# An adaLN block of delta-memory attention and FP4 FFN: a ring of three projection batches, and two additions moved to GpSimd

### What is the reference?

```python
mod = (silu(c) @ wmod).reshape(4, 6, 1, -1)            # sa, ca, ga, sb, cb, gb
h = layernorm(x) * (1 + ca) + sa
q, k, v = l2norm(heads(h @ Wq)), l2norm(heads(h @ Wk)), heads(h @ Wv)
beta, fast, slow = sigmoid(h @ Wb), sigmoid(h @ Wfd + bfd), sigmoid(h @ Wsd + bsd)
k_beta = k * beta
flux = clip(sigmoid(silu(k_beta @ Wtf1 + btf1) @ Wtf2 + btf2), 0.01, 0.99)
cs = cumsum(log(decay + 1e-6), axis=-1)                # for fast and for slow
w = exp(cs[:, :, -1:] - cs)                            # weight of a token: all later decays
M = einsum('bhld,bhle->bhde', k_beta * w, v * beta) / (w.sum(axis=2) + 1e-6)
o = alpha * (q @ M_fast) + (1 - alpha) * (q @ M_slow)  # alpha = 0.5 + 0.3 * flux
x = x + ga * (o @ Wo)
h = layernorm(x) * (1 + cb) + sb
x = x + gb * fp4_linear(silu(fp4_linear(h, w_gate)) * fp4_linear(h, w_up), w_down)
```

### What was edited?

- The ring of projections holds three batches instead of two, and the four lists of steps are written anew.
- `GC`, the sums of the later tiles' log decays: before, TensorE added them up with one matmul for each distance of tiles, eight in all per batch. Now GpSimd forms suffix sums over the tiles in place with three additions (distances 1, 2, 4), and TensorE takes two matmuls. A ninth constant, `trile`, is built for it.
- `GE` and `GF`, the sum of the weights: before, eight matmuls of 32 columns added into one; now one matmul of 256 columns, and VectorE adds up the eight parts with one reduction.
- `L1`: the shift of the second norm was added on VectorE at the head of `Q`; now GpSimd adds it, right behind the multiplication.
- The load of batch 0 is two transfers, each with its semaphore, and batch 1 is loaded ahead of the small tables and of the FFN's weights.
- The variance's epsilon is a third column beside mean and variance, and a reduction over two columns takes the place of an addition of a constant.

```diff
-    KRING = 2
+    KRING = 3
...
-            sp.dma_start(x_all[:, 0], x_v[0]).then_inc(S["x0"], 16)
+            for k in range(2):
+                sp.dma_start(x_all[:, 0, 4 * k:4 * k + 4], x_v[0][:, 4 * k:4 * k + 4]).then_inc(S["x0" if k == 0 else "x0b"], 16)
...
+            def GC(b):                                        # GpSimd
+                pool.wait_ge(S["lf"], b + 1)
+                for k, d in enumerate((1, 2, 4)):
+                    if k:
+                        pool.wait_ge(S["sfx"], 3 * b + k)
+                    g.tensor_tensor(lf[:, 0:T - d, :], lf[:, 0:T - d, :], lf[:, d:T, :], ALU.add).then_inc(S["sfx"], 1)
...
             def L1(i):                                        # GpSimd
...
+                pool.wait_ge(S["u"], i + 1)
+                h2 = q_x[:, (i + Q_NORM) % 2, QF0:QCOLS].rearrange("p (t d) -> p t d", t=2)
+                g.tensor_tensor(h2, h2, mb[:, b, 1, :].unsqueeze(1).to_broadcast([P, 2, D]), ALU.add).then_inc(S["h2"], 1)
...
             def GF(b):                                        # VectorE
-                v.tensor_scalar(rt1[:, :], t[:, 0:2 * H], 1e-6, 1.0 / FLUX_GAIN, ALU.add, ALU.mult).then_inc(S["g_free"], 1)
+                v.tensor_reduce(ws[:, :], t[:, 0:T * 2 * H].rearrange("p (t c) -> p c t", t=T), axis=AX.X, op=ALU.add)\
+                    .then_inc(S["g_free"], 1)
                 dve.wait_ge(S["g_free"], slot_g[("TOT", b)] + 1)
+                v.tensor_scalar(rt1[:, :], ws[:, :], 1e-6, 1.0 / FLUX_GAIN, ALU.add, ALU.mult).then_inc(S["rt1"], 1)
...
             def Q(s):                                         # VectorE
                 if s - Q_NORM < PAIRS:
-                    h2 = q_x[:, r, QF0:QCOLS].rearrange("p (t d) -> p t d", t=2)
-                    dve.wait_ge(S["u"], s - Q_NORM + 1)
-                    v.tensor_tensor(h2, h2, mb[:, (s - Q_NORM) // NP_, 1, :].unsqueeze(1).to_broadcast([P, 2, D]),
-                                    ALU.add).then_inc(S["h2"], 1)
                     dve.wait_ge(S["h2"], s - Q_NORM + 1)
...
             def GC(b):                                        # TensorE
-                pe.wait_ge(S["lf"], b + 1)
+                pe.wait_ge(S["sfx"], 3 * b + 3)
                 t = bank_g(("TRI", b))[:, 0:T * 2 * H].rearrange("p (t c) -> p t c", t=T)
                 te.matmul(t, tri[:, :], lf[:, :, :], start=True, stop=False)
-                for d in range(1, T):
-                    last = te.matmul(t[:, 0:T - d, :], ones[:, :], lf[:, d:T, :], start=False, stop=(d == T - 1))
-                last.then_inc(S["g_full"], 1)
+                te.matmul(t[:, 0:T - 1, :], trile[:, :], lf[:, 1:T, :], start=False, stop=True).then_inc(S["g_full"], 1)
 
             def GE(b):                                        # TensorE
-                for n in range(T):
-                    last = te.matmul(t, ones[:, :], wexp[:, n, :], start=(n == 0), stop=(n == T - 1))
-                last.then_inc(S["g_full"], 1)
+                te.matmul(bank_g(("TOT", b))[:, 0:T * 2 * H], ones[:, :], wexp[:, :, :].rearrange("p t c -> p (t c)"),
+                          start=True, stop=True).then_inc(S["g_full"], 1)
...
-                v.tensor_scalar(veb[:, r, :], mvb[:, r, :, 1], 1e-5, None, ALU.add).then_inc(S["veb"], 1)
+                v.tensor_reduce(veb[:, r, :], mvb[:, r, :, 1:3], axis=AX.X, op=ALU.add).then_inc(S["veb"], 1)
```

More of the change, by code:

```diff
@@ L59 @@
     "gpsimd": """
[L60 to L64, removed]
@@ L65 @@
-        O3:15 QO:17 QR:18 L1:15 QO:18 QR:19 GH:3 QO:19 QR:20 QO:20 QR:21 QO:21""",
-    "scalar": """
[L67 to L76, removed]
@@ L77 @@
-    "vector": """
[L78 to L86, removed]
@@ L87 @@
-    "tensor": """
[L88 to L97, removed]
+        P0:0 P0:1 P0:2 GO:0 GC:0 GB:0 GE:0 V0:0 V1:0 V2:0 P0:3 V3:0 GF:0 GO:1 GC:1 GB:1 W2:0 GE:1 V0:1 V1:1 V2:1
@@ new lines @@
+        O3:0 GF:1 V3:1 O3:1 L1:0 GC:2 QR:4 L1:1 O3:2 QO:4 GB:2 QR:5 O3:3 GE:2 V0:2 V1:2 V2:2 L1:2 QO:5 W3:0 GO:2
+        V3:2 GF:2 QR:6 O3:4 GB:3 L1:3 QO:6 O3:5 GC:3 L1:4 QR:7 GH:0 GE:3 QR:8 QO:7 O3:6 V0:3 L1:5 QO:8 V1:3 L1:6
+        QR:9 V2:3 V3:3 QR:10 QO:9 O3:7 O3:8 GF:3 L1:7 QO:10 GO:3 QR:11 O3:9 GH:1 L1:8 QO:11 QR:12 L1:9 O3:10
+        QO:12 L1:10 QR:13 O3:11 QR:14 QO:13 L1:11 QO:14 O3:12 QR:15 O3:13 L1:12 O3:14 QO:15 GH:2 L1:13 QR:16
+        QR:17 QO:16 O3:15 QO:17 L1:14 L1:15 QR:18 QR:19 QO:18 GH:3 QO:19 QR:20 QR:21 QO:20 QO:21""",
@@ new lines @@
+    "scalar": """
+        setup:0 KW:0 PX:0 PX:1 PX:2 PP:0 PP:1 PX:3 PP:2 PX:4 PP:3 PX:5 MB:0 PX:6 XN:8 PP:4 PP:5 GA:0 XN:9 PX:7
+        PP:6 PX:8 GD:0 GS:0 XN:10 PP:7 PX:9 XN:11 PP:8 PX:10 W1:0 PP:9 GE:0 GA:1 PX:11 PP:10 GG:0 XN:12 PP:11
+        GD:1 GS:1 O2:0 PX:12 XN:13 XN:14 O2:1 GE:1 PP:12 GA:2 L1:0 O2:2 PX:13 L1:1 PX:14 O2:3 XN:15 QA:4 GG:1
+        PP:13 GD:2 W3:0 GS:2 L1:2 QA:5 PX:15 N4:0 PP:14 PP:15 L1:3 F1:0 GE:2 O2:4 N4:1 GA:3 QA:6 O2:5 GS:3 O2:6
+        F1:1 N4:2 L1:4 F3:0 F1:2 GG:2 QA:7 O2:7 GD:3 QA:8 F4:0 N4:3 L1:5 F1:3 O2:8 F3:1 L1:6 N4:4 F1:4 F3:2 QA:9
+        F4:1 QA:10 GE:3 O2:9 N4:5 L1:7 F1:5 F4:2 N4:6 L1:8 QA:11 F1:6 O2:10 GG:3 F3:3 L1:9 N4:7 QA:12 F3:4 F4:3
+        F1:7 L1:10 O2:11 F3:5 N4:8 F1:8 QA:13 O2:12 F3:6 QA:14 F4:4 N4:9 L1:11 O2:13 F1:9 O2:14 L1:12 F4:5 QA:15
+        N4:10 F4:6 F3:7 L1:13 F1:10 N4:11 F1:11 QA:16 F4:7 F3:8 O2:15 F3:9 QA:17 F4:8 L1:14 N4:12 F3:10 F1:12
+        N4:13 L1:15 F1:13 QA:18 F4:9 F3:11 QA:19 F4:10 F4:11 N4:14 F1:14 N4:15 F1:15 F3:12 QA:20 F3:13 QA:21
+        F4:12 F4:13 F3:14 F4:14 F3:15 F4:15""",
@@ new lines @@
+    "vector": """
+        P0:0 MV:0 XN:0 XN:1 XN:2 XN:3 P0:1 PP:0 XN:4 XN:5 PP:1 P0:2 PP:2 XN:6 GA:0 P0:3 PP:3 W0:0 GB:0 XN:7 GK:0
+        PP:4 W1:0 PP:5 GE:0 PP:6 PP:7 GA:1 GF:0 W2:0 GB:1 PP:8 PP:9 GY:0 GG:0 GK:1 PP:10 GA:2 O1:0 O1:1 GE:1
+        O1:2 PP:11 O3:0 GF:1 GB:2 O3:1 L1:0 O1:3 GY:1 L1:1 GG:1 Q:4 O3:2 PP:12 QT:4 GK:2 Q:5 O3:3 GF:2 L1:2 GE:2
+        O1:4 QT:5 PP:13 PP:14 L1:3 O1:5 PP:15 F1:0 GA:3 Q:6 GB:3 O3:4 GK:3 O1:6 L1:4 QT:6 O3:5 F1:1 GY:2 GG:2
+        Q:7 L1:5 F1:2 Q:8 O1:7 QT:7 O1:8 O3:6 GE:3 QT:8 GF:3 F1:3 L1:6 Q:9 O3:7 F1:4 Q:10 QT:9 O1:9 O3:8 GY:3
+        L1:7 QT:10 F1:5 Q:11 L1:8 GG:3 O3:9 O1:10 QT:11 F1:6 Q:12 L1:9 O1:11 O1:12 O3:10 QT:12 L1:10 F1:7 Q:13
+        O3:11 F1:8 Q:14 QT:13 L1:11 O1:13 O1:14 O3:12 QT:14 F1:9 Q:15 L1:12 O3:13 O3:14 QT:15 L1:13 L1:14 O1:15
+        F1:10 Q:16 F1:11 Q:17 QT:16 O3:15 QT:17 L1:15 F1:12 Q:18 F1:13 Q:19 QT:18 QT:19 F1:14 Q:20 F1:15 Q:21
+        QT:20 QT:21""",
@@ new lines @@
+    "tensor": """
+        setup:0 KW:0 PX:0 PX:1 PX:2 PP:0 PP:1 PX:3 PP:2 PX:4 PP:3 PX:5 MB:0 PX:6 PP:4 PP:5 PX:7 PP:6 PX:8 GC:0
+        PP:7 PX:9 GE:0 PP:8 PX:10 PP:9 V0:0 V1:0 PX:11 V2:0 PP:10 V3:0 GG:0 PP:11 GC:1 O1:0 O1:1 O2:0 PX:12 O1:2
+        O2:1 PP:12 O3:0 O3:1 GE:1 O1:3 V0:1 O2:2 V1:1 PX:13 V2:1 PX:14 V3:1 O3:2 O2:3 GG:1 PP:13 GC:2 O3:3 W3:0
+        GE:2 O1:4 PX:15 O1:5 N4:0 PP:14 PP:15 F1:0 O2:4 N4:1 O2:5 V0:2 O3:4 O1:6 V1:2 V2:2 O3:5 O2:6 F1:1 V3:2
+        N4:2 F3:0 F1:2 O1:7 GG:2 O1:8 O2:7 O3:6 GC:3 F4:0 GE:3 N4:3 F1:3 O2:8 F3:1 V0:3 N4:4 O3:7 F1:4 F3:2 V1:3
+        O1:9 V2:3 F4:1 O3:8 V3:3 O2:9 N4:5 F1:5 F4:2 O3:9 N4:6 O1:10 F1:6 O2:10 GG:3 F3:3 O1:11 N4:7 F3:4 O1:12
+        O3:10 F4:3 F1:7 O2:11 F3:5 N4:8 O3:11 F1:8 O1:13 O2:12 F3:6 O1:14 F4:4 O3:12 N4:9 O2:13 F1:9 O2:14 O3:13
+        F4:5 O3:14 O1:15 N4:10 F4:6 F3:7 F1:10 N4:11 F1:11 F4:7 F3:8 O2:15 F3:9 O3:15 F4:8 N4:12 F3:10 F1:12
+        N4:13 F1:13 F4:9 F3:11 F4:10 F4:11 N4:14 F1:14 N4:15 F1:15 F3:12 F3:13 F4:12 F4:13 F3:14 F4:14 F3:15
+        F4:15""",
@@ L148, in adaln_block_kernel @@
         st6 = sb("st6", [P, NB, T, 6])
-        mv = sb("mv", [P, NB, T, 2])
+        mv = sb("mv", [P, NB, T, 3])
         ve = sb("ve", [P, NB, T])
@@ L157, in adaln_block_kernel @@
         ones = sb("ones", [P, P])
+        trile = sb("trile", [P, P])
+        ws = sb("ws", [P, 2 * H])
         mask = sb("mask", [P, H, DK])
@@ L216, in adaln_block_kernel @@
         st6b = sb("st6b", [P, 2, 2, 6])
-        mvb = sb("mvb", [P, 2, 2, 2])
+        mvb = sb("mvb", [P, 2, 2, 3])
         veb = sb("veb", [P, 2, 2])
@@ L258, in adaln_block_kernel @@
                     slot[(f, i)] = len(slot)
-        declare("x0", "wmod", "w", "wsm", "wo", "wraw0", "wffn", "a_free", "out", "pool_c", "const", "w_am", "w_s",
+        declare("x0", "x0b", "wmod", "w", "wsm", "wo", "wraw0", "wffn", "a_free", "out", "pool_c", "const", "w_am", "w_s",
                 "w_q", "w_hq", "wd0", "ve", "rstd", "nmr", "kb", "hmid", "hin0", "hin", "lf", "g_free",
@@ L264, in adaln_block_kernel @@
                 "eg1", "eg", "lnss", "rn", "lg", "hz", "al0", "yt", "nmrb", "bias0", "scB", "xn0", "w_rs",
-                "w_t", "bn", "mv", "nmean", "cf", "rt", "mrt", "coef", "bnb", "mvb", "h2", "w_sp", "x1",
+                "w_t", "bn", "mv", "nmean", "cf", "rt", "rt1", "mrt", "sfx", "coef", "bnb", "mvb", "eps", "h2", "w_sp", "x1",
                 "x2", "x3", "q_am", "q_sp", "q_rs", "q_r", "q_A", "q_t", "q_q", "q_o")
@@ L297, in _ @@
```

(48 more changed lines are left out.)

### Where does the old version spend its time?

How to read it: one execution, slowest core, us unless ns; L and a number is a source line. 1 busy time by engine, 2 the same in 40 slices (tenths; PEclk the granted TensorE clock), 3 DMA queues, 4 the chain that set the end, 5 groups by cost and what they waited for, 6 DMA issues and landing times.

```text
span 236.0 us, 3611 instructions
## 1 busy us (share of the span) xinstructions
PE 198.1 (84%) x1028; PEld 146.2 (62%) x1028; DVE 180.8 (77%) x442; ACT 148.1 (63%) x330; POOL 136.4 (58%) x153
## 2 busy tenths in 40 slices
PE   0898199998999899697499999999988868569984
PEld 0543195455966587355368887876786647357873
DVE  2549945989687787988979999898998989547730
ACT  2278737799999978655885757445537535543442
POOL 6301137608793595988484797865575395475240
PEclk9999779999999999999979999999999999958999
DMA  6590000000000000000000000010001000000011
GB/s 194 123 249 1 0 0 4 0 0 0 4 1 0 0 1 3 0 0 0 1 0 3 22 22 4 0 46 0 3 22 46 3 22 22 22 3 21 26 44 44
DMA packets 11340, 5.66 MB, mean 24 GB/s; under 512 B 1653, under 2 KB 11193, under 8 KB 11321
## 3 DMA queue, kind: packets, MB, share of 16 engines
q1 hardware_dynamic: 11008, 5.31, 8.2%
q10 hardware_dynamic: 312, 0.13, 0.2%
HBM read 3.34 MB, written 2.10 MB: 23 GB/s over the span
## 4 chain that ended last, share of the span: by engine, by line
PE 24%; issue 10%; DVE 9%; POOL 8%; ACT 3%; POOLq 1%; DVEq 0%; ACTq 0%
PE pv L1098 5%; POOL q_o L450 5%; PE pa L1096 5%; PE pv L1060 3%; DVE q_x L909 2%; POOL q_r L438 2%; DVE q_am L893 2%; PE pa L1087 2%; PE pa L1119 2%; PE pg L1045 2%; PE pa L1107 2%; DVE q_r L912 1%; PE pv L1079 1%; ACT q_A L639 1%; PE pa L1069 1%
## 5 line engine op out<-in xcount | busy, mean ns | idle before, releaser
L450 POOL TENSOR_TENSOR q_o<-q_r,q_sp 128x960 f32<-128x960 f32 (+2 forms) x18 | 30.6, 1698 | 20.3 <-DVE q_r L912 15.4
L438 POOL TENSOR_TENSOR q_r<-q_x,q_rs 128x960 f32<-128x960 f32 (+2 forms) x18 | 29.7, 1652 | 15.3 <-DVE q_rs L901 15.3
L1022 PE MATMUL pa<-wcat,hT 128*128 128x496 f32 x64 | 29.6, 587 | 0.6 <-ACT hqT L645 0.5
L1096 PE MATMUL pa<-guT,hqT 128*128 128x352 f32 x64 | 26.0, 490 | 1.2 <-ACT hqT L645 1.1
L1119 PE MATMUL pa<-wdg,fqT 128*128 128x128 f32 x192 | 26.7, 275 | 0.0
L654 ACT ACTIVATE sgl<-pa 128x352 f32<-128x352 f32 x32 | 14.6, 463 | 18.4 <-PE pa L1096 16.1
L909 DVE SCALAR_TENSOR_TENSOR q_x<-q_A,q_r 128x960 f32<-128x960 f32 (+2 forms) x18 | 18.7, 1037 | 9.2 <-ACT q_A L639 9.0
L1098 PE MATMUL pv<-guT,hqT 128*128 128x352 f32 x64 | 25.1, 475 | 0.4 <-DVE oc L850 0.3
L1119 PEld LDWEIGHTS pa<-wdg,fqT 128*128 128x128 f32 x192 | 24.0, 192 | 0.0
L923 DVE TENSOR_TENSOR q_x<-sgl,pv 128x352 f32<-128x352 f32 x32 | 15.9, 516 | 7.2 <-PE pv L1098 6.1
L406 POOL TENSOR_TENSOR vs<-kvg,cw 128x256 f32<-128x256 f32 x32 | 19.2, 627 | 2.6 <-DVE cw L808 2.6
(11 more groups left out here) (144 smaller groups left out, 477.0 us busy)
## 6 DMA issues: line engine op xcount, KB each, us to landing
x_all<-in_L_attn_x_dram SPq DMA_DIRECT2D x4, 512.0 KB, 6.4
out_dram<-x_all SPq DMA_DIRECT2D x16, 128.0 KB, 1.8
wmod_sb<-in_L_wmod_dram SPq DMA_DIRECT2D x1, 384.0 KB, 4.5
wraw<-in_L_ffn_w_down_dram SPq DMA_DIRECT2D x1, 176.0 KB, 4.4
wraw<-in_L_ffn_w_gate_dram SPq DMA_DIRECT2D x1, 128.0 KB, 3.4
wraw<-in_L_ffn_w_up_dram SPq DMA_DIRECT2D x1, 128.0 KB, 3.0
wcat<-in_L_attn_Wq_dram ACTq DMA_DIRECT2D x1, 64.0 KB, 3.5
wcat<-in_L_attn_Wk_dram ACTq DMA_DIRECT2D x1, 64.0 KB, 4.4
```

Source lines behind the costliest of these rows:

```text
L438: g.tensor_tensor(blocks(q_r[:, s % 2, c]), blocks(q_x[:, s % 2, c]), spread(q_rs[:, s % 2, n]), ALU.mult)\
L450: g.tensor_tensor(blocks(q_o[:, s % 2, c]), blocks(q_r[:, s % 2, c]), spread(q_sp[:, s % 2, n]), ALU.mult)\
L1022: te.matmul(bank_a(("PP%d" % k, i))[:, 0:NCAT], hT[:, b, 2 * j + k, :], wcat[:, :], start=True, stop=True).then_inc(S["a_full"], 1)
L1096: te.matmul(bank_a(("G%d" % k, i))[:, 0:I], lhs, guT[:, 0, :], start=True, stop=True)\
```

### How fast was the old version?

| | |
|---|---|
| median of 3 runs | 239.03 us (237.57 to 239.46) |
| the profiled execution's own time | 237.73 us |
| its span | 236.0 us |
| TensorE (PE) busy | 198.1 us, 84% |
| VectorE (DVE) busy | 180.8 us, 77% |
| ScalarE (ACT) busy | 148.1 us, 63% |
| GpSimd (POOL) busy | 136.4 us, 58% |
| mean granted TensorE clock | 0.964 |

### Did it help?

Change in run time: -6.6%.

The kernel after takes 222.61 us (222.36 to 222.84, 4 runs) against 238.3 us before (237.4 to 239.46) on the same chip: 0.934 of the time, 95% interval 0.929 to 0.939. Some 15.7 us went, about twice the forecast, and just beyond the forecast's range.

What follows compares the result with a forecast made beforehand. VectorE was taken to bound the kernel where the change acts. 5.5 (VectorE) + 1.5 (TensorE) + 2 (ring and loads) - 1.5 (tail), about 7.5 us off 239.0, gave 231.5 us, range 223 to 239 us.

Steps and rivals of the forecast that it cites:

- That work taken from VectorE comes off the time nearly whole: 180 to 200 us: VectorE bounds, busy 18.22 of 20 us, so what leaves it shortens the time nearly whole.
- The shift at 7.5 us, by 468 ns each: Second norm: VectorE loses the shift, sixteen additions of 468 ns, 7.5 us in all.
- VectorE's net saving of 5.5 us: VectorE: the lost shift less the added reductions of the weights' sums, about 5.5 us net.
- The reduction of the weights' sums: VectorE gets four reductions from PSUM, estimated at 0.4 to 0.6 us each, about 2 us.
- The epsilon column: Variance's epsilon as a column: should change next to nothing.
- One to two us from TensorE: Two summing groups lose about 11 us; not the steady bound, so 1 to 2 us counted, where gates hold up memory.
- Two us from ring and loads: Start: earlier loads and third batch fill idle time and bring the second norm's work forward, 2 us.
- No term for the new lists: Gain counted only for earlier loads and third batch, 2 us; the new order named only as starving TensorE if slower.
- GpSimd's extra step on the chain of the slots: Slower case: 0.7 us in sixteen rounding slots on their chain, TensorE starved at the end, about 244 us; chance 0.13 for slower.
- One to two us given back in the tail: Tail, 200 to 215 us: no engine full, second norm on the last chain; longer GpSimd step costs 1 to 2 us.

### Why the forecast had the direction and missed the size

**The main cause.** The 15.7 us come from the new order of the steps and the moved operations together; neither makes them alone. With the operations moved but lists, ring and loads of before, the kernel took 242.8 us (1.021 of before). With new lists, ring and loads but every operation where it had been, it took 237.4 us (0.994). Both together take 222.6 us (0.934). The traces show how the two need each other. With new lists, ring and loads alone, VectorE's idle time between the first and the last rounding slot fell from 23.3 to 16.8 us, but its work there rose from 129.5 to 132.7 us, since operations that GpSimd holds up were held up longer: the shift took 13.2 us instead of 7.5, the addition of the epsilon 7.8 instead of 5.9. Moving the operations then took 13.0 us of work out of the slots at the same idle time, and the slots became 13.2 us shorter. How much of the 6.6% belongs to the order and how much to the operations depends on which is put in first, so it has no one answer. An order written for the operations as they were before was not tried.

**What failed.** The forecast added up its parts as if each had one price in any order, with no term for the new lists beyond 2 us, and it took VectorE's busy share for the pace of the kernel. Two of its terms were also much too small: 1 to 2 us for TensorE's sums, which are worth 5.3, and 2 us for ring and loads, which are worth 6.5.

**That work taken from VectorE comes off the time nearly whole.** This step failed as it was put, from a VectorE busy for 18.2 of 20 us in one window. With the shift alone moved in the old lists the kernel became no faster, 240.6 against 238.1 us: VectorE's work between the slots fell by only 0.9 us, because other operations were held up in the shift's place (the slot's scale went from 6.1 to 10.1 us), and its idle time rose by 3.9. In the new lists the step holds better: the shift alone put back there costs 7.5 us, for 12.3 us of VectorE's work. A high busy share told that VectorE was loaded, not that it set the pace of the old order.

**The shift at 7.5 us, by 468 ns each.** The right row for the wrong order. In the new lists the same addition on VectorE takes 13.3 us, 830 ns each, since it often starts while GpSimd is at work. That putting it back also costs 7.5 us of time is a coincidence. The trace before already had the spread in it, 414 to 906 ns, with two of the sixteen held up.

**VectorE's net saving of 5.5 us.** In total it was 2.8 us (180.8 to 178.0 busy). The reduction of the weights' sums was sized right (416 ns each). The epsilon column, forecast at next to nothing, took 3.4 us off (5.9 to 2.5 us for the second norm), because a reduction replaced an operation that GpSimd lengthens. Against it, two operations of four executions each grew: the gates' bias addition from 2.5 to 4.5 us, the one behind the weights' sums, which now reads SBUF and not PSUM, from 0.7 to 2.5 us.

**One to two us from TensorE.** The work removed was sized about right: 17.0 us became 4.8. Its worth was not: with both sums put back the kernel took 227.9 us, 5.3 more, although GpSimd and VectorE then had less to do. About half of that lies ahead of the first slot, which began 2.7 us later, and half in the slots, where TensorE was busy for 127.2 of 138.9 us and VectorE idle for 5.0 us more. That TensorE isn't the bound in the steady stretch was no reason to count so little.

**Two us from ring and loads.** With both put back the kernel took 229.2 us, 6.5 more than after; the first slot began at 75.0 us instead of 70.0. The direction was right, the size a third. The granted clock between 30 and 60 us was lower as well, 0.77 instead of 0.94; its part in the difference was not separated, nor that of ring and loads.

**No term for the new lists.** What the order won shows in TensorE's waits for GpSimd's rounded products: 11.0 us before with a longest of 4.6, and 2.2 us after with a longest of 0.7; with new lists, ring and loads but no operation moved it was 4.8 us, with a longest of 1.4. The tail shows the clock that hung on it. Between 200 and 215 us before, TensorE was busy for 9.96 us at a granted clock of 0.77; about the same work after, from 184 to 199 us, has it busy for 13.18 us at 1.00, which is 2.4 GHz. Before, TensorE had stood idle for 4.57 us up to 208.67 us, and from 207.5 to 212.5 us the granted clock was 0.50, the 1.2 GHz level. A pair of products then took 1.38 us, which takes 0.76 at 1.00 (start and length in us, in brackets the idle time ahead):

```profile
202.10 0.76 PE L1096 MATMUL pa<-guT,hqT 128*128 128x352 f32 x2
208.67 0.69 PE L1087 MATMUL pa<-ident,q_o 128*128 128x128 f32 x2 [4.57 <-POOL q_o L450]
210.43 1.38 PE L1096 MATMUL pa<-guT,hqT 128*128 128x352 f32 x2
```

**GpSimd's extra step on the chain of the slots.** This was the way to a slower kernel, at about 244 us (11 us less 5.5 on 239.0 is 244.5). With the old lists all the moved operations did take 242.8 us, but the forecast's mechanism is only part of that: the shift alone took 240.6 us there, and with all of them TensorE also waited for GpSimd's suffix sums, once for 8.2 us. In the new lists it did not come to that, as the shift put back on VectorE cost time. That the order prevented it, and not GpSimd's idle time, is argued and not shown.

**One to two us given back in the tail.** The direction is borne out, but no run sizes it alone. The chain that ended last holds the moved shift four times after, 0.71 to 0.78 us each and 3.0 us in all; before, it held the same addition on VectorE three times at 0.42 to 0.43 us.

What a single part is worth depends on the rest: put back one by one, the shift (7.5), the sums (5.3) and ring and loads (6.5) add up to 19.3 us, more than the whole gain. The epsilon column had no run of its own. The three operations together cost 14.8 us when put back, 2.0 more than shift and sums one by one, but the runs of that kernel spread by more than this, so its worth in time is not shown.

### What carries over to other kernels?

Where engines run hand-ordered lists, price a moved operation and its new order together: cut the trace at the repeated stage's first and last step, and ask for each stretch how much of the bounding engine is work and how much is waiting. Here order won back waiting, and only where little of it was left did work taken off come off the time; but order also changed the work, by what it made two engines do at once. Before a saving is taken from a mean duration, look at the least and the greatest: an operation that spreads from 414 to 906 ns is one that a neighbour lengthens, and a new order changes its price.

### What did the runs show of the hardware?

VectorE's additions of two SBUF operands and its operations with a constant are held up while GpSimd runs a large product. With the shift back on VectorE in the new lists, a shift that began at 143.80 us took 1.29 us, to 0.29 us behind the end of GpSimd's product (142.98 to 144.80 us), where it takes 0.42 alone. With the shift alone moved in the old lists, a slot's scale of 60 columns that began at 97.67 us took 1.52 us, to 0.05 us behind the end of a product (97.32 to 99.14 us), where it takes 0.19 alone:

```profile
97.67 1.52 DVE L897 TENSOR_SCALAR q_sp<-q_am 128x60 f32<-128x60 f32 x1
97.32 1.82 POOL L453 TENSOR_TENSOR q_o<-q_r,q_sp 128x960 f32<-128x960 f32 x1
```

The Trainium skill, page "SBUF — State Buffer", section "Who interferes with whom", says that a VectorE instruction with two SBUF inputs contends with a GpSimd instruction that reads SBUF, for a port pair that is held under an exclusive lock; these rows agree. GpSimd's power of two values per partition does not follow it: a shift begun at 158.67 us, inside such a power (158.38, for 0.70 us), took its plain 0.42 us, and so did one begun at 163.98 us in the kernel before (the power from 163.74 us, for 0.70 us).

Operations with one operand in PSUM, and reductions, kept their time: the FFN's product of an SBUF and a PSUM operand took 505 to 523 ns in all of its 32 executions before, and the variance's reduction 156 to 159 ns after, where the addition of a constant that it replaced took 169 to 879 ns:

```profile
L871 DVE TENSOR_SCALAR veb<-mvb x16: 169/254/879, 58.2 to 193.2; 128x2 f32<-128x2 f32 x16
L901 DVE TENSOR_REDUCE veb<-mvb x16: 156/157/159, 64.3 to 183.2; 128x2 f32<-128x4 f32 x16
```

The same section of that page of the Trainium skill says that a reduction never contends on this chip, and that operations with a constant can; these rows agree. So the same arithmetic, written as a reduction over one more column, was both shorter and steady.
